# Low parts of units 6 and 7 turned later in their tiles; first pieces of x and W smaller, requested by two engines, with the index work behind them

### What is the reference?

```python
base = x @ W_base.T + b_base                     # x 2048 x 1024, W_base 1024 x 1024
a = x @ A.T                                      # 16 numbers for each sample
user_part = einsum('bor,br->bo', B_user[user_indices], a)
item_part = einsum('bor,br->bo', B_item[item_indices], a)
y = base + 2.0 * (user_part + item_part + a @ W_common.T)
```

### What does the change do?

There are three groups of edits.

**Second half.** On TensorE, in the second tile of units 4 and 5, `pack_entries(u)` comes after two chunks and `turn_low(u + 2)` after six, where both came after one. `pack_entries(2)` moves ahead of all the work of unit 3. On VectorE `take_a(6)` comes one gather's products earlier and `take_a(7)` one later. On ScalarE `make_x_hi(7, 1)` moves ahead of `copy_low(6)`.

**Start.** Unit 0's x comes in five pieces (1, 1, 2, 2 and 2 chunks). The first chunk of W is requested in two halves by ScalarE, the rest by SP, the indices after the second chunk of W. VectorE makes the high part of the first piece of x itself. Its index work is cut up and put behind the first low parts. TensorE has 30 small matmuls instead of 34 and 18, `first_tiles(0)` works through one half of the outputs at a time, and `rank_samples` comes after three chunks.

**End.** SP waits for the four additions too. GpSimd's waits for additions and stores move inside the branch that is not taken.

```diff
+FIRST = ((0, 1), (1, 2), (2, 4), (4, 6), (6, 8))
@@ SP
-            sp.dma_start(idx_i[:, :], idx).then_inc(idx_loaded, 16)
             load_x(0, 0)
-            load_w(0)
             load_x(0, 1)
             load_w(1)
+            sp.dma_start(idx_i[:, :], idx).then_inc(idx_loaded, 16)
             sp.dma_start(a_raw[:, :, :], a_t).then_inc(a_loaded, 16)
             load_x(0, 2)
             load_w(2)
             load_x(0, 3)
             load_w(3)
+            load_x(0, 4)
             load_w(4)
...
+            sp.wait_ge(added, 16 * ADDED)
             for i in range(2):
                 sp.wait_ge(stored[i], stores[i])
@@ GpSimd
+            last_chunk = pool.to_reg(TABLE_CHUNKS - 1)
             pool.wait_ge(longest_ready, 1)
-            pool.wait_ge(added, 16 * ADDED)
-            for i in range(2):
-                pool.wait_ge(stored[i], stores[i])
-            last_chunk = pool.to_reg(TABLE_CHUNKS - 1)
             with pool.If(pool.value_load(longest_i[0:1, 0:1], ...) > P):
+                pool.wait_ge(added, 16 * ADDED)
+                for i in range(2):
+                    pool.wait_ge(stored[i], stores[i])
@@ ScalarE
-            make_x_hi(0, 0)
-            make_w_hi(0)
+            for half, loaded in enumerate((w_half_loaded, w_loaded[0])):
+                o = slice(half * BANK, (half + 1) * BANK)
+                act.dma_start(w_raw[:, 0, o], w_t[:, 0, o]).then_inc(loaded, 16)
+            make_first_w_hi(0, w_half_loaded)
+            make_first_w_hi(1, w_loaded[0])
...
             evacuate(8)
+            make_x_hi(7, 1)
             copy_low(6)
-            make_x_hi(7, 1)
             evacuate(9)
@@ VectorE
+            dve.wait_ge(x0_loaded[0], 16)
+            dve.tensor_copy(x_piece(x_hi, 0, 0), x_piece(x_raw, 0, 0)).then_inc(x_first_hi, 1)
+            make_x_lo(0, 0)
+            make_w_lo(0)
+            make_x_lo(0, 1)
             dve.wait_ge(idx_loaded, 16)
...          # three index operations
+            make_w_lo(1)
+            make_x_lo(0, 2)
+            make_w_lo(2)
...          # five index operations
+            make_w_lo(3)
...          # the rest, the places of the entries
+            make_onehot(0)
+            make_x_lo(0, 3)
+            make_w_lo(4)
+            make_x_lo(0, 4)
...          # the low part of A
             make_w_lo(5)
             take_rows_alone(0)
+            make_x_lo(1, 0)
             make_w_lo(6)
+            make_x_lo(1, 1)
             make_onehot(1)
...
-            row_products(3, range(0, 3))
+            row_products(3, range(0, 2))
             take_a(6)
-            row_products(3, range(3, 4))
+            row_products(3, range(2, 4))
             take_entries(4)
...
-            row_products(4, range(0, 2))
+            row_products(4, range(0, 3))
             take_a(7)
-            row_products(4, range(2, 4))
+            row_products(4, range(3, 5))
             take_entries(5)
@@ TensorE, first_tiles(k)
-                pe.wait_ge(x_hi_done, h + 1)
-                pe.wait_ge(w_hi_done, k + 1)
-                for t in range(UT):
-                    for half in range(HALVES):
+                if h:
+                    pe.wait_ge(x_hi_done, high_pieces(0, h))
+                else:
+                    pe.wait_ge(x_first_hi, 1)
+                for half in range(HALVES):
+                    if k == 0 or half == 0:
+                        pe.wait_ge(w_hi_done, k + half + 1 if k == 0 else k + 2)
+                    for t in range(UT):
                         pe.matmul(main(t, half), x_hi[:, 0, k, x[t]], w_hi[:, k, o[half]], ...)
@@ TensorE, the list
-            keep_busy(34)
+            keep_busy(30)
+            for k in range(3):
+                first_tiles(k)
             rank_samples()
-            keep_busy(18)
-            for k in range(4):
-                first_tiles(k)
+            first_tiles(3)
+            first_tiles(4)
             pack_rows(0)
-            first_tiles(4)
             first_tiles(5)
...
+                if u == 3:
+                    pack_entries(2)
                 left_of(u, (True, True))
...
                 elif u in (4, 5):        # second tile
-                    base(t1, range(0, 1))
+                    base(t1, range(0, 2))
+                    pack_entries(u)
+                    base(t1, range(2, 6))
                     turn_low(u + 2)
-                    pack_entries(u)
-                    base(t1, range(1, KC)).then_inc(tile_done, 1)
+                    base(t1, range(6, KC)).then_inc(tile_done, 1)
```

More of the change, by code:

```diff
@@ L71, in select_base, with piece_of, last_piece, low_pieces @@
     return cols_of(s)[0][0] * P
[L74 to L80, removed]
+def piece_of(u, h):
+    n = KC // PIECES
+    return FIRST[h] if u == 0 else (h * n, (h + 1) * n)
+def last_piece(u):
+    return (len(FIRST) if u == 0 else PIECES) - 1
+def low_pieces(u, h):
+    return h + 1 if u == 0 else len(FIRST) + (u - 1) * PIECES + h + 1
+def high_pieces(u, h):
+    return low_pieces(u, h) - 1
 def rec_kernel(nc, idx, x_t, w_t, a_t, bias, common_t, table, out):
@@ L193, in rec_kernel @@
         idx_loaded, a_loaded = sem("idx_loaded"), sem("a_loaded")
-        x0_loaded = [sem(f"x0_loaded{i}") for i in range(PIECES0)]
+        x0_loaded = [sem(f"x0_loaded{i}") for i in range(len(FIRST))]
         x_loaded = [[sem(f"x_loaded{i}_{h}") for h in range(PIECES)] for i in range(RING)]
         w_loaded = [sem(f"w_loaded{k}") for k in range(KC)]
+        w_half_loaded, x_first_hi = sem("w_half_loaded"), sem("x_first_hi")
         last_loaded, left_loaded = sem("last_loaded"), sem("left_loaded")
@@ L412, in make_x_hi, with make_first_w_hi @@
                 act.activation(x_piece(x_hi, u, h), x_piece(x_raw, u, h), ACT.Copy).then_inc(x_hi_done, 1)
+            def make_first_w_hi(half, loaded):
+                o = slice(half * BANK, (half + 1) * BANK)
+                act.wait_ge(loaded, 16)
+                act.activation(w_hi[:, 0, o], w_raw[:, 0, o], ACT.Copy).then_inc(w_hi_done, 1)
             def make_w_hi(k):
@@ L455, in make_acc_hi @@
                 act.activation(acc_hi[s - ADDED], sums[s], ACT.Copy).then_inc(acc_hi_done, 1)
-            make_x_hi(0, 0)
-            make_w_hi(0)
+            for half, loaded in enumerate((w_half_loaded, w_loaded[0])):
+                o = slice(half * BANK, (half + 1) * BANK)
+                act.dma_start(w_raw[:, 0, o], w_t[:, 0, o]).then_inc(loaded, 16)
+            make_first_w_hi(0, w_half_loaded)
+            make_first_w_hi(1, w_loaded[0])
             make_x_hi(0, 1)
             make_w_hi(1)
+            make_x_hi(0, 2)
+            make_w_hi(2)
             act.wait_ge(a_loaded, 16)
             act.activation(a_hl[:, :, 0:R], a_raw[:, :, :], ACT.Copy, scale=2.0).then_inc(a_hi_done, 1)
-            make_x_hi(0, 2)
-            make_w_hi(2)
+            make_w_hi(3)
             make_x_hi(0, 3)
-            make_w_hi(3)
             make_w_hi(4)
+            make_x_hi(0, 4)
             make_x_hi(1, 0)
@@ L925, in first_tiles @@
             def first_tiles(k):
-                h = k // (KC // PIECES0)
+                h = [k0 <= k < k1 for k0, k1 in FIRST].index(True)
                 o = [slice(half * BANK, (half + 1) * BANK) for half in range(HALVES)]
                 x = [slice(j * P, (j + 1) * P) for j in range(UT)]
-                pe.wait_ge(x_hi_done, h + 1)
-                pe.wait_ge(w_hi_done, k + 1)
-                for t in range(UT):
-                    for half in range(HALVES):
+                if h:
+                    pe.wait_ge(x_hi_done, high_pieces(0, h))
+                else:
+                    pe.wait_ge(x_first_hi, 1)
[3 more added lines that the diff above has]
+                    for t in range(UT):
                         pe.matmul(main(t, half), x_hi[:, 0, k, x[t]], w_hi[:, k, o[half]], start=(k == 0), stop=False)
-                pe.wait_ge(x_lo_done, h + 1)
+                pe.wait_ge(x_lo_done, low_pieces(0, h))
                 for t in range(UT):
@@ L1032, in _ @@
                 elif u == 3:
-                    base(t0, range(1, 2))
-                    pack_entries(2)
-                    base(t0, range(2, 3))
+                    base(t0, range(1, 3))
                     turn_low(5)
```

31 lines of the change are left out of this document (10 added, 21 removed).

### Where does the old version spend its time?

The page is one execution under the profiler, slowest core; times in us unless marked ns, Lnnn a source line. Parts: engine busy times, 40 slices in busy tenths (PEclk is TensorE's granted clock), DMA queues, the critical chain, the costliest instruction groups (busy, mean ns, idle before and its releaser), DMA issues.

```text
span 238.5 us, 2975 instructions
## 1 busy us (share of the span) xinstructions
PE 224.6 (94%) x1125; PEld 181.0 (76%) x1125; DVE 173.4 (73%) x222; ACT 55.9 (23%) x81; POOL 72.6 (30%) x76
## 2 busy tenths in 40 slices
PE   8899999999999999999999959999999999999950
PEld 7688887878777887788877748787887888788830
DVE  5899466599996999499866799996999976620000
ACT  3777417321023200221023020300203001300210
POOL 5000420053334125246531145442545652000000
PEclk9999999999999999999999988999999999999996
DMA  6999996978678676979998879555556488600220
GB/s 189 401 394 346 264 405 254 265 248 290 234 213 335 250 265 197 311 252 254 358 328 327 305 243 344 209 223 209 181 202 223 201 183 199 225 3 3 88 88 1
DMA packets 14383, 56.70 MB, mean 238 GB/s; under 512 B 4036, under 2 KB 4164, under 8 KB 10380
## 3 DMA queue, kind: packets, MB, share of 16 engines
q0 software_dynamic: 7488, 34.78, 43.3%
q1 hardware_dynamic: 6880, 21.73, 25.7%
HBM read 63.67 MB, written 10.49 MB: 311 GB/s over the span
## 4 chain that ended last, share of the span: by engine, by line
PE 77%; DMA 11%; DVE 5%; issue 2%; ACT 1%; POOL 1%; SPq 0%; POOLq 0%; DVEq 0%
PE main_ps L909 18%; PE main_ps L910 17%; PE main_ps L911 17%; DMA rows<-table,fetch 9%; DVE acc_lo_raw L631 4%; PE main_ps L963 3%; PE main_ps L935 3%; PE main_ps L939 3%; PE main_ps L943 3%; PE ps_a L863 3%; PE ps_a L864 3%; PE ps_b L880 2%; DMA w_lo_raw<-w_t 2%; PE main_ps L956 1%; PE ps_a L896 1%
## 5 line engine op out<-in xcount | busy, mean ns | idle before, releaser
L631 DVE SCALAR_TENSOR_TENSOR acc_lo_raw<-rows,a_entry,acc_lo_raw 128x1024 f32<-128x1024 f32 x75 | 96.3, 1283 | 6.9 <-DMA rows<-table,fetch 4.7
L348 POOL DMA_INDIRECT rows<-table,fetch x48 | 62.0, 1292 | 120.4 <-DVE acc_lo_raw L631 85.5
L909 PE MATMUL main_ps<-w_hi,x_hi 128*128 128x512 f32 x224 | 89.6, 400 | 0.0
L910 PE MATMUL main_ps<-w_lo,x_hi 128*128 128x512 f32 x224 | 88.1, 393 | 0.0
L911 PE MATMUL main_ps<-w_hi,x_lo 128*128 128x512 f32 x224 | 87.8, 392 | 0.0
L911 PEld LDWEIGHTS main_ps<-w_hi,x_lo 128*128 128x128 f32 x224 | 42.5, 190 | 9.2
L909 PEld LDWEIGHTS main_ps<-w_hi,x_hi 128*128 128x128 f32 x224 | 42.4, 189 | 8.6
L910 PEld LDWEIGHTS main_ps<-w_lo,x_hi 128*128 128x128 f32 x224 | 42.5, 190 | 8.2
L445 ACT ACTIVATE out_sb<-main_ps 128x1024 f32<-128x1024 f32 x15 | 15.3, 1025 | 71.0 <-PE main_ps L975 36.2
L412 ACT ACTIVATE x_hi<-x_lo_raw 128x1024 fp32r<-128x1024 f32 (+1 forms) x18 | 17.1, 959 | 26.6 <-DMA x_lo_raw<-x_t 26.6
L631 DVE SCALAR_TENSOR_TENSOR x_lo_raw<-rows,a_entry,x_lo_raw 128x1024 f32<-128x1024 f32 x15 | 19.3, 1284 | 4.8 <-DMA rows<-table,fetch 4.4
(11 more groups left out here) (97 smaller groups left out, 135.5 us busy)
## 6 DMA issues: line engine op xcount, KB each, us to landing
out<-out_sb SPq DMA_DIRECT2D x15, 512.0 KB, 6.7
x_lo_raw<-x_t SPq DMA_DIRECT2D x14, 512.0 KB, 8.9
w_lo_raw<-w_t SPq DMA_DIRECT2D x8, 512.0 KB, 7.4
x_lo_raw<-x_t SPq DMA_DIRECT2D x4, 256.0 KB, 4.9
rows<-table,fetch POOLq DMA_INDIRECT x48
out<-out_sb SPq DMA_DIRECT2D x2, 256.0 KB, 2.4
out_sb<-table SPq DMA_DIRECT2D x6, 64.0 KB
out_sb<-common_t SPq DMA_DIRECT2D x2, 64.0 KB
```

The lines of the kernel that those rows point to most:

```text
L348: pool.indirect_dma_start(out=rows[:, n % SLOTS, :], out_offset=None, in_=table_chunks, in_offset=bass.IndirectOffsetOnAxis(ap=fetch[:, s, ...
L631: return dve.scalar_tensor_tensor(to, rows_r, a_r, to, ALU.mult, ALU.add)
L909: pe.matmul(to, x_hi[:, u % RING, k, x], w_hi[:, k, o], start=start, stop=False)
L910: pe.matmul(to, x_hi[:, u % RING, k, x], w_lo[:, k, o], start=False, stop=False)
```

### What were the times without the change?

| | us |
|---|---|
| median of 3 runs | 240.63 (240.09 to 242.85) |
| the profiled execution | 240.09 |
| its span, first to last instruction | 238.5 |
| outside the span | 1.6 |
| TensorE busy | 224.6 (94%) |
| VectorE busy | 173.4 (73%) |
| GpSimd busy | 72.6 (30%) |
| ScalarE busy | 55.9 (23%) |
| mean granted TensorE clock | 0.983 |

### What was predicted before the run?

TensorE, busy 94% of the span, was taken as the bound. From 240.1: -4.4 (unit 6), -0.8 (start), +0.7 (unit 7), -5.6 (end) = 230.0 us; own range 228.4 to 231.7, whole range 228.4 to 234.0.

### Faster or slower?

The edit saved 3.3% of the run time.

| | before | after |
|---|---|---|
| median of 4 runs, us | 240.36 (240.08 to 242.85) | 232.33 (231.9 to 235.61) |
| the profiled execution, us | 240.09 | 232.4 |
| its span, us | 238.5 | 230.8 |
| mean granted TensorE clock | 0.983 | 1.0 |

The ratio is 0.967 (0.962 to 0.973): 8.0 us faster, 2.3 us short of the forecast, inside its range.

The account below looks back on a forecast made before the run.

Parts of the forecast that it names:

- Unit 6: TensorE's wait before unit 6's low-part transposes goes: 2.7 us, plus 1.7 of low clock behind it, together -4.4.
- the cover: At pack_entries(4), `info` ready at 138.0 and TensorE there at 138.6: 0.6 us to spare.
- The end: GpSimd's load, branch and DRAIN go under TensorE's matmuls, leaving 0.45 us behind the last landing: -5.6 us.
- the rival in which it stays last: At the end only load and branch leave, the DRAIN stays last: 1.3 us gained, 234.3; chance 0.12.
- The start: Earlier first chunk 1.5 us, less 0.4 for `rank_samples` and 0.3 for a wait: -0.8, between -0.5 and 1.5 gained.
- The first chunk ends at 8.6, 1.5 us earlier: Step of the start: W's second half lands at 5.5, then ten matmuls at 0.23 us each, 2.3 us.
- The start gives nothing: Rival: clock not up at the first chunk, 12 matmuls 0.2 us slower each, 2.4 on top, 232.4; chance 0.09.
- `onehot(1)`: Behind the start, VectorE is late with unit 1's packing input: a TensorE wait of 0.3 us, between 0 and 1.5.
- Unit 7: New TensorE wait before `rank_a(7)` for x's last low part: +0.7 us, between 0 and 2.0.
- 2.1 us of lead: VectorE's lead in unit 5, between 0.8 and 4.0 us, part of it given back to gathers; readies x at 152.5.
- `rank_a(6)`: TensorE's existing 0.5 us wait before it, for x of unit 6; the range allowed it gone or not.
- the rival in which the loads of x lose to the gathers: Units 6 and 7: four half loads of x each 3.9 us later, 15.5 in all, 245.5; chance 0.03.

Follow-up runs that it names:

- e1: The kernel before with the end's edits alone; 234.48 us, ratio 0.985 to before.
- e3: The kernel before with the second half's and the end's edits, its start unchanged; 231.40 us, ratio 0.970 to before.
- e2: The kernel before with the second half's edits alone; 236.89 us, ratio 0.990 to before.
- e4: The kernel after with 39 small matmuls ahead of the stream in place of 30; 230.96 us, ratio 0.968 to before.
- e7: e4 with set 1's one-hot matrices made straight behind take_rows_alone(0) on VectorE; 230.91 us, ratio 0.962 to before.
- e9: e7 with x's last low part one gather's products earlier, plus unit 6's second half of x requested right behind its first; 233.11 us, no ratio.
- e5: e3 with pack_entries(2) back two chunks into unit 3's first tile; 232.37 us, ratio 0.967 to before.
- e10: e4 with the low part of unit 7's second half of x one gather's products earlier; 230.09 us, ratio 0.958 to before.

### Why the prediction came out as it did

**Unit 6: right.** Forecast -4.4, measured -4.26. `info` was ready at 138.0 as forecast (VectorE's 137.69 + 0.29) and wanted at 140.7, so the cover was 2.7 us and not 0.6: TensorE came there 2.1 us later than I had put it, since it was 1.2 behind before and not 0.8 ahead. e1 adds a limit to the term: 1.7 of the 4.4 is a fall of the clock that the profiled execution of before had and two runs of e1 had not. In the two traces that have the wait, what the edit takes away is 2.1 and 2.7 us, and the rest comes in some executions. In the medians the second half gives 2.5 to 3.1 us in the medians and not the 3.7 of the forecast (4.4 - 0.7): not every execution of before has the fall.

**The end: right, and shown alone.** Forecast -5.6, measured -5.64; e3 against e2 gives 5.5 in the medians. The DRAIN goes with the branch, not with the landing. That drops the rival in which it stays last. In all thirteen traces GpSimd's closing DRAIN took 4.37 us, with stores outstanding or none, beginning anywhere from 206.7 to 233.8. A wait for another engine or a transfer would hardly be so equal, so I take it for GpSimd's own; what it consists of stays open. The Trainium skill's constant of about 12 ns for such DRAINs (VectorE: DVE Perf Modes, The DRAIN you can't avoid) does not hold here, and the measured 4372 ns decide.

**The start: wrong, and it is most of the missing 2.4 us.** This is the step that failed: "The first chunk ends at 8.6, 1.5 us earlier". Its arrivals were right. TensorE began at 5.41 (forecast 5.3), the second half of W gave its high part at 6.3, and with the clock up earlier (e4) the chunk ended at 8.9. But I took steps of 0.23 from the rows of a kernel that had 52 small matmuls before the first group of the stream, and whose clock had risen during them. After has 30, and its first eight large matmuls ran at half speed. I had the case among the rivals ("The start gives nothing", 232.4, chance 0.09), and its mechanism is what happened. Its price was not: I had put twelve slow matmuls and 2.4 us, the trace has eight, and the chunk ended 1.6 us later than forecast. That the profiled execution took 232.4 all the same is luck; the other 0.8 came from other parts. The chance was too small: the rows said that 34 small matmuls had only just been enough (0.11 us each, the 18 behind them under 0.07), and I read that as a doubt where it was the nearest evidence that there is. At `rank_a(0)` the forecast was -1.1 (1.5 gained, 0.4 for `rank_samples`) and the trace has +0.39. (Seven small matmuls at 1.18 / 18 are 0.46 us and not 0.4, a slip without weight.)

**`onehot(1)`: the size.** I took 0.3 between 0 and 1.5; between `rank_a(0)` and the small transposes ahead of `rank_a(1)` (30.47, before 29.62) after loses 0.46. e7 shows that this move of `onehot(1)` does not take it away: another result of VectorE is then late by as much.

**Unit 7: the number right, its working wrong.** Forecast +0.7, measured +0.86. I gave VectorE 2.1 us of lead and TensorE an arrival at 151.8. VectorE had no lead left (154.8 against 154.6) and TensorE came at 153.81 + 0.23 = 154.04, itself 2.2 us later than forecast: two errors of over 2 us against each other, so that the number is luck. Where the lead went is in the trace. VectorE ended x_lo(6, 0) 1.4 us ahead (111.75, before 113.17), then stood 2.8 us for a gather, and ended `onehot(4)` 0.34 us behind (120.41, before 120.07). I had expected the gathers to take half of the lead by being slow. They took all of it, and not by being slow. Below stand, from the chain of waits, that gather in before and then in after, and from the timeline of GpSimd in after the addition ahead of it:
```profile
108.00 8.65 DMA rows<-table,fetch
```
```profile
108.63 8.36 DMA rows<-table,fetch
```
```profile
106.26 2.06 POOL L376 DMA_INDIRECT out<-acc_lo_raw,to_row  x1 [2.53 <-DMA out<-out_sb]
```
The gather takes no longer than before; it is requested 0.6 us later, although VectorE is ahead. It stands in GpSimd's list behind an addition to the output, and in after that waits 2.53 us for the store of a tile, requested 0.87 us later than in before (98.24, before 97.37) because TensorE is late. ScalarE's exchange was as forecast: `x_hi(7, 1)` over at 149.3, `low` copied at 149.7 (forecast 150.1 and 150.6).

**`rank_a(6)`: missed.** I named the 0.5 us wait before it and asked only whether it went. It doubled, to 0.98 in the trace; between those transposes and `rank_a(6)` after loses 0.38. The timelines of SP and ScalarE say how: x's second half of unit 6 was requested at 112.77 (before 111.99), 0.78 later, as TensorE was; and it landed 12.2 us later, when its high part began at 125.01 (before 11.8, at 123.78). The last 0.4 is the transfer's own. That the gathers took it is argued, not shown, but e9 shows the same trade in the other direction. Nor is it shown that the change has a part in it. Up to this place e1 has the lists of before, and its trace has more, timeline of TensorE:
```profile
127.04 0.30 PE L864 MATMUL ps_a<-x_hi,a_hl 128*32 128x256 f32 x1 [1.42 <-DVE x_lo L546]
```
In the traces with the old start the wait lies between 0.49 and 1.42 us. So 0.4 more or less here is within what single executions differ by, and the rival in which the loads of x lose to the gathers is neither confirmed nor excluded as a small effect; at its price of 10 us and more it did not come.

**Sum.** -4.26 - 5.64 as forecast, +0.86 for unit 7 as forecast, and +0.39 + 0.46 + 0.38 + 0.12 for start, `onehot(1)`, `rank_a(6)` and the rest in place of -0.8: -7.69. The forecast's own range, 228.4 to 231.7, is narrower than its three ranges give when their ends are added up (228.1 to 232.6); the measured 232.33 lies between the two upper ends.

### What carries over to other kernels?

Put what GpSimd has to do at the end (a branch, its DRAIN) ahead of the last stores; it is 5.6 us for the price of moving two waits. A start that begins earlier is worth little until TensorE's clock is up (here 30 small matmuls ahead of it were too few, and 39 were enough), so count the steps of the first chunk, and don't go by the clock column there. When an engine is given lead, ask what in its list ends at a transfer, and what stands ahead of that transfer in the list of the engine that requests it: the lead lasts only as far as that. Compare two changed kernels on the same chip, by trace and by medians, when the kernel that both are measured against varies by more than they differ.

### What did the runs show of the hardware?

- GpSimd's closing DRAIN takes 4372 or 4373 ns in all kernels read, those of VectorE and SP 63 and 7 ns in after.
- The clock fell behind an idle stretch of TensorE of 2.7 us (before) and of 2.0 us (e5), and did not behind 2.1 us (e1) and 2.0 us (e9's profile): stretches of one length go either way. Runs of one kernel differ by 2 to 3 us with it (e1: spans of 231.6 and 232.0 at a mean clock of 1.0, 233.7 and 235.1 at 0.993 and 0.985).
- TensorE's clock rose at a different time in executions of one start: the 39 small matmuls took 4.34 us in e4 and 3.89 in e10.
- A store of 256 KB landed 2.0 to 2.8 us after its request at the quiet end of after.
